# First cross attention of a Perceiver block: who places the queries, when the sums are turned, who adds the last of them, and when the output weights are fetched

### What does this kernel compute?

```python
def _L0_xattn_ref(x, y, Wq, bq, Wk, bk, Wv, bv, Wkv_dca, bkv_dca, qn_w, qn_b, kn_w, kn_b, kn_dca_w, kn_dca_b, Wo, bo):
    ...
    y_dca = y[:, -DCA:, :]
    y_main = y[:, :-DCA, :]
    ...
    q = _ln((x @ Wq + bq).reshape(b, s1, H, HD), qn_w, qn_b)
    kv = jnp.concatenate([y_main @ Wk + bk, y_main @ Wv + bv], axis=-1)
    kv = kv.reshape(b, s2, H, 2 * HD)
    k = _ln(kv[..., :HD], kn_w, kn_b)
    v = kv[..., HD:]
    qT = q.transpose(0, 2, 1, 3)
    ctx = _attn(qT, k.transpose(0, 2, 1, 3), v.transpose(0, 2, 1, 3))
    ctx = ctx.transpose(0, 2, 1, 3).reshape(b, s1, QDIM)
    ...
    ctx = ctx + DCA_WEIGHT * ctx_dca
    return ctx @ Wo + bo
...
x = x + _L0_xattn_ref(_layernorm(x, axis=-1), ctx_1024, ...)
```

### What does the change do?

- The queries are scaled and placed into the block-diagonal operand `qbd` by ScalarE, four activations for each half, in place of four VectorE operations.
- The sums of a half are turned, reduced and inverted at step 30 from its start, and the inverse spread and multiplied in at step 31; before, 29 and 30.
- Entries move: the values V3 to V9 and Vc, and in AHEAD the context turns Y00, Y10, Y11 and Y30, and the keys K000 and K021. The last sequence runs one step more.
- In the last sequence, the last six tiles are added to the sums by VectorE, one step after their subtraction; before, by GpSimd.
- Wo and bo are fetched during x0b, once the last context is turned, into the buffer `xn` of the enclosing program and a new tile; before, x0c fetched them at its start.

```diff
--- before.py
+++ after.py
@@ -314,14 +314,21 @@
         ctxT = st.sb("ctxT", [P, HG0, B * S])
         y = st.sb("y", [P, KT, DKV])
         y_loaded = st.sem("y_loaded")
+        wo, bo = c.xn, st.sb("bo", [P, D])
+        wo_loaded = st.sem("wo_loaded")
 
         def load_context(sp, row):
             sp.dma_start(y[:, 0:FULL, :], row[0:FULL * P].rearrange("(t p) n -> p t n", p=P)).then_inc(y_loaded, 16)
             sp.dma_start(y[0:TAIL0, FULL, :], row[FULL * P:MAIN0]).then_inc(y_loaded, 16)
 
         x0_queries_and_side_keys(nc, c, d, ps, qT, wkv, bk, kn, ctxT, load_context)
-        x0_main_attention(nc, c, d, ps, qT, wkv, bk, kn, ctxT, y, load_context, y_loaded)
-        x0_output(nc, c, d, ps, ctxT)
+        def load_output(sp):
+            sp.dma_start(wo[:, :, :], d["L0_xattn_Wo"].rearrange("(g p) n -> p g n", p=P)).then_inc(wo_loaded, 16)
+            sp.dma_start(bo[:, :], d["L0_xattn_bo"].rearrange("(a n) -> a n", a=1).partition_broadcast(P)
+                         ).then_inc(wo_loaded, 16)
+
+        x0_main_attention(nc, c, d, ps, qT, wkv, bk, kn, ctxT, y, load_context, y_loaded, load_output)
+        x0_output(nc, c, d, ps, ctxT, wo, bo, wo_loaded)
 
 
 def x0_queries_and_side_keys(nc, c, d, ps, qT, wkv, bk, kn, ctxT, load_context):
@@ -626,7 +633,7 @@
                     evacuate(g + 1)
 
 
-def x0_main_attention(nc, c, d, ps, qT, wkv, bk, kn, ctxT, y, load_context, y_loaded):
+def x0_main_attention(nc, c, d, ps, qT, wkv, bk, kn, ctxT, y, load_context, y_loaded, load_output):
 
 
 
@@ -636,6 +643,7 @@
 
     with Stage(nc, "x0b") as st:
         SLOTS, LAG_SUB, LAG_PV = 18, 15, 17
+        LATE = KT + 7
         COLS = H0 * S // 2
         GC = 4 * S
         chunks = [(0, 3), (3, 3), (6, 3), (9, 4)]
@@ -674,11 +682,11 @@
                 out.setdefault(int(n), []).append((what[0], *(int(x, 16) for x in what[1:])))
             return out
 
-        HERE = entries("0:T02 0:K030 1:K031 2:W03 3:T03 3:K100 4:K101 5:W10 5:V0 6:T10 6:K110 6:V1 7:K111 7:V2 8:W11 9:T11 "
-                       "9:K120 9:V3 10:K121 10:V4 11:W12 12:T12 12:V5 12:V6 13:K130 14:K131 15:W13 16:T13 16:V7 18:V8 19:V9 "
-                       "20:Va 21:Vb 22:Vc")
-        AHEAD = entries("11:Y00 13:Y01 16:K000 17:K001 17:Y10 17:Y11 18:W00 19:T00 19:K010 20:K011 21:W01 22:T01 22:Y20 "
-                        "22:Y21 23:K020 23:Y30 24:K021 24:Y31 25:W02")
+        HERE = entries("0:T02 0:K030 1:K031 2:W03 3:T03 3:K100 4:K101 5:W10 5:V0 6:T10 6:K110 6:V1 7:K111 7:V2 8:W11 8:V3 "
+                       "9:T11 9:K120 9:V4 10:K121 11:W12 11:V5 12:T12 12:V6 13:K130 14:K131 14:V7 15:W13 15:V8 16:T13 "
+                       "18:V9 20:Va 21:Vb 23:Vc")
+        AHEAD = entries("12:Y00 13:Y01 15:Y10 16:K000 16:Y11 17:K001 18:W00 19:T00 19:K010 20:K011 21:W01 22:T01 22:Y20 "
+                        "22:Y21 23:K020 24:K021 24:Y30 24:Y31 25:W02")
 
         def made_at(part, n):
             ahead = [] if part == "last" else AHEAD.get(n, [])
@@ -696,9 +704,9 @@
             put((0, e))
         for seq in range(B):
             part = "first" if seq == 0 else "last" if seq == B - 1 else "body"
-            for n in range(TILES + 18 if part == "last" else TILES):
-
-                for what, at in (("sums", 29), ("inverse", 30), ("maxima", 13)):
+            for n in range(TILES + 19 if part == "last" else TILES):
+
+                for what, at in (("sums", 30), ("inverse", 31), ("maxima", 13)):
                     f = half_at(part, n, at)
                     if f is not None:
                         put((what, 2 * seq + f))
@@ -741,6 +749,7 @@
                 for b in range(1, B):
                     sp.wait_ge(y_done, 8 * b)
                     load_context(sp, d["ctx_1024"][b])
+                load_output(sp)
 
             @block.tensor
             def _(pe):
@@ -835,7 +844,7 @@
                             mm = pe.transpose(ps[:, M_BANK, t * P:(t + 1) * P],
                                               rowmax[:, f % 2, t:t + 1].broadcast_to([P, P]), c.ident[:, :])
                         mm.then_inc(max_spread, 1)
-                    f = half_at(part, n, 29)
+                    f = half_at(part, n, 30)
                     if f is not None:
                         bank, nth = place["sums", 2 * seq + f]
                         pe.wait_ge(kv_free[bank], nth + 1)
@@ -844,7 +853,7 @@
                             mm = pe.transpose(ps[:, bank, t * P:(t + 1) * P], total[f % 2][:, t * P:(t + 1) * P], c.ident[:, :])
                         mm.then_inc(sum_flipped, 1)
                         pe.sem_inc(kv_full[bank], 1)
-                    f = half_at(part, n, 30)
+                    f = half_at(part, n, 31)
                     if f is not None:
                         bank, nth = place["inverse", 2 * seq + f]
                         pe.wait_ge(kv_free[bank], nth + 1)
@@ -919,7 +928,7 @@
 
                 def step(part, seq, n):
                     t = lagged(part, n, LAG_SUB)
-                    if t is not None and t % KT:
+                    if t is not None and t % KT and not (part == "last" and t >= LATE):
                         half, kt = (t % TILES) // KT, t % KT
                         m = size(kt)
                         src, old = ring[0:m, slot_of(seq, t), :], total[half][0:m, :]
@@ -957,13 +966,6 @@
                 v.tensor_scalar(headkn[:, :], headsum[:, :], kn[:, 1:2], None, ALU.mult).then_inc(ready, 1)
                 for bank in KV_BANKS:
                     v.sem_inc(kv_free[bank], 1)
-
-                def place_queries(seq, half):
-                    for j in range(4):
-                        rows = slice(32 * j, 32 * j + 32)
-                        v.tensor_scalar(qbd[rows, 2 * half:2 * half + 2, S * j:S * j + S],
-                                        qT[rows, 2 * half:2 * half + 2, seq * S:seq * S + S], kn[rows, 0:1], None, ALU.mult
-                                        ).then_inc(q_placed, 1)
 
                 def take(seq, e):
                     bank, nth = place[seq, e]
@@ -991,17 +993,7 @@
                         v.wait_ge(w_done, 8 * seq + (4 * half + j + 1))
                         v.sem_inc(kv_free[bank], 1)
 
-                place_queries(0, 0)
-
                 def step(part, seq, n):
-                    if n == 6:
-                        if part != "first":
-                            v.wait_ge(scored, TILES * seq)
-                        place_queries(seq, 1)
-                    if n == KT + 6 and part != "last":
-                        v.wait_ge(scored, TILES * seq + KT)
-                        place_queries(seq + 1, 0)
-
                     t = lagged(part, n, LAG_SUB)
                     if t is not None:
                         m = size(t % KT)
@@ -1010,8 +1002,16 @@
                             v.wait_ge(max_spread, 2 * seq + t // KT + 1)
                         v.wait_ge(kept, TILES * seq + (t + 1))
                         v.tensor_tensor(slot, slot, ps[0:m, M_BANK, :], ALU.subtract).then_inc(shifted, 1)
-
-                    f = half_at(part, n, 29)
+                    t = lagged(part, n, LAG_SUB + 1)
+                    if part == "last" and t is not None and t >= LATE:
+
+                        m = size(t % KT)
+                        v.wait_ge(exp_done, TILES * seq + (t + 1))
+                        v.wait_ge(summed, (KT - 1) * (2 * seq + 1) + (t % KT - 1))
+                        v.tensor_tensor(total[1][0:m, :], total[1][0:m, :], ring[0:m, slot_of(seq, t), :], ALU.add
+                                        ).then_inc(summed, 1)
+
+                    f = half_at(part, n, 30)
                     if f is not None:
                         inv = inverse[:, f % 2, :]
                         v.wait_ge(sum_flipped, 2 * seq + f + 3)
@@ -1128,7 +1128,24 @@
                 ins.then_inc(prepared, 1)
                 act.wait_ge(prepared, 2)
 
+                def place_queries(seq, half):
+                    for j in range(4):
+                        rows = slice(32 * j, 32 * j + 32)
+                        act.activation(qbd[rows, 2 * half:2 * half + 2, S * j:S * j + S],
+                                       qT[rows, 2 * half:2 * half + 2, seq * S:seq * S + S], ACT.Identity,
+                                       scale=kn[rows, 0:1]).then_inc(q_placed, 1)
+
+                act.wait_ge(ready, 1)
+                place_queries(0, 0)
+
                 def step(part, seq, n):
+                    if n == 6:
+                        if part != "first":
+                            act.wait_ge(scored, TILES * seq)
+                        place_queries(seq, 1)
+                    if n == KT + 6 and part != "last":
+                        act.wait_ge(scored, TILES * seq + KT)
+                        place_queries(seq + 1, 0)
                     f = half_at(part, n, 30)
                     if f is not None:
                         act.wait_ge(pv_done, TILES * seq + KT * f + KT)
@@ -1147,22 +1164,14 @@
```

(16 more changed lines are left out.)

### What did one profiled run look like?

One profiled execution on the slowest core, in us unless ns is written; L12 is line 12 of the kernel. 1 busy time (PEld: TensorE's weight loads), 2 busy tenths in 40 slices (PEclk: granted clock), 3 DMA queues, 4 the chain that ended last, 5 costly groups with the idle time before them and its releaser, 6 DMA issues. The chain is left out here.

```text
span 2599.4 us, 45868 instructions
## 1 busy us (share of the span) xinstructions
PE 2277.8 (88%) x16206; PEld 1809.3 (70%) x16212; DVE 1655.2 (64%) x2676; ACT 1182.7 (46%) x2172; POOL 1042.8 (40%) x724
## 2 busy tenths in 40 slices
PE   4598899989987699987997899999999998788866
PEld 2576677767765488875776688888888876566644
DVE  3457787778787333334532388878888883676763
ACT  1345555555554133322312476766677662333242
POOL 3157788878887000000110154555455560100230
PEclk9689999999997799997998999999999998899979
DMA  3000000000000211202313100000000001211200
GB/s 109 1 26 26 27 2 27 27 27 2 27 2 2 80 53 63 65 21 67 79 35 107 33 18 18 27 26 10 19 26 26 1 1 65 63 37 44 78 0 17
DMA packets 104280, 89.91 MB, mean 35 GB/s; under 512 B 32753, under 2 KB 82433, under 8 KB 104081
## 3 DMA queue, kind: packets, MB, share of 16 engines
q1 hardware_dynamic: 103792, 87.28, 11.0%
q0 software_dynamic: 288, 0.00, 0.0%
HBM read 86.22 MB, written 1.05 MB: 34 GB/s over the span
## 5 line engine op out<-in xcount | busy, mean ns | idle before, releaser
L2249 POOL TENSOR_TENSOR xT<-xT,x1b_ring 128x512 f32<-128x512 f32 (+1 forms) x176 | 249.2, 1416 | 211.8 <-ACT x1b_ring L2379 205.6
L914 POOL TENSOR_TENSOR x0b_krstd<-x0b_krstd,minus_half 128x24 f32<-128x24 f32 x64 | 269.4, 4209 | 101.8 <-DVE x0b_krstd L984 78.0
L934 POOL TENSOR_TENSOR xT<-xT,x0b_ring 128x512 f32<-128x512 f32 (+1 forms) x176 | 252.1, 1432 | 82.4 <-ACT x0b_ring L1143 72.4
L111 DVE TENSOR_TENSOR x1b_plo<-x1b_ring,x1b_phi 128x512 fp32r<-128x512 f32 (+1 forms) x208 | 221.1, 1063 | 5.2 <-issue 4.9
L1143 ACT ACTIVATE x0b_ring<-x0b_ring 128x512 f32<-128x512 f32 (+1 forms) x208 | 130.9, 631 | 188.6 <-DVE x0b_ring L1012 182.3
L2394 ACT ACTIVATE x1b_ring<-x_ps,x1b_keymask 128x512 f32<-128x512 f32 (+1 forms) x208 | 143.1, 688 | 132.9 <-DVE xT L2321 126.9
L1036 DVE TENSOR_TENSOR x0b_ring<-x_ps,x0b_krstd 128x512 f32<-128x512 f32 (+1 forms) x208 | 142.6, 686 | 76.2 <-PE x_ps L819 74.8
L116 PE MATMUL x_ps<-x1b_qy,x1b_yT 128*128 128x512 f32 (+1 forms) x416 | 175.9, 423 | 4.3 <-ACT x1b_ring L2394 2.9
L2321 DVE SCALAR_TENSOR_TENSOR xT<-x_ps,x1b_keymask,xT 128x512 f32<-128x512 f32 (+1 forms) x176 | 131.2, 746 | 58.3 <-PE x_ps L118 57.4
L116 PE MATMUL x_ps<-x1b_phi,x1b_yv 128*128 128x512 f32 (+1 forms) x416 | 165.9, 399 | 1.5 <-ACT x1b_out_sb L2361 1.5
L118 PE MATMUL x_ps<-x1b_qy,x1b_yT 128*128 128x512 f32 (+1 forms) x416 | 164.3, 395 | 0.0
(11 more groups left out here) (587 smaller groups left out, 5748.1 us busy)
## 6 DMA issues: line engine op xcount, KB each, us to landing
x_y<-in_ctx_dram SPq DMA_DIRECT2D x8, 1536.0 KB
x_y<-in_ctx_dram SPq DMA_DIRECT2D x24, 512.0 KB, 3.8
a_wn<-in_L_attn_W_Q_dram SPq DMA_DIRECT2D x16, 256.0 KB, 3.1
a_wn<-in_L_attn_W_K_dram SPq DMA_DIRECT2D x16, 256.0 KB, 3.5
a_wn<-in_L_attn_W_V_dram SPq DMA_DIRECT2D x16, 256.0 KB, 4.2
a_won<-in_L_attn_W_O_dram SPq DMA_DIRECT2D x16, 256.0 KB, 2.8
x1a_wq<-in_L_xattn_Wq_dram SPq DMA_DIRECT2D x4, 1024.0 KB, 11.5
x1c_wo<-in_L_xattn_Wo_dram SPq DMA_DIRECT2D x8, 512.0 KB, 7.3
```

The costliest lines, as they stand in the source:

```text
L111: return v.tensor_tensor(lo, exact, hi.bitcast(F32), ALU.subtract)
L914: ins = g_.tensor_tensor(r, r, c.minus_half[:, 0:8].unsqueeze(1).broadcast_to([P, whole, 8]), ALU.pow)
L934: g_.tensor_tensor(total[half][0:m, :], old, src, ALU.add).then_inc(summed, 1)
L2249: g_.tensor_tensor(total[half][0:m, :], old, src, ALU.add).then_inc(summed, 1)
```

### How long did it take before?

| | |
|---|---|
| median of 3 launches | 2612.16 us (2611.98 to 2613.95) |
| the profiled execution | 2601.18 us, span 2599.4 us |
| mean granted TensorE clock | 0.944 of full speed |
| busy: TensorE, VectorE, ScalarE, GpSimd | 88%, 64%, 46%, 40% of the span |
| memory traffic | 89.91 MB, mean 35 GB/s |
| first and last scores of x0b | 139.4 us, 815.5 us |
| output projection (x0c) | 858.5 to 874.4 us |

### What did the forecast say?

The prediction took TensorE as the limit between first and last scores, busy 77.5 of 85 us. Its terms, 17 + 3.5 + 5.5 = 26 us saved, gave 2586 us, range 2574 to 2598 us.

### Faster or slower?

The edit saved 1.6% of the run time.

| | before | after |
|---|---|---|
| median of the timed launches | 2613.05 us | 2569.16 us |
| ratio, 95% interval | | 0.9844 (0.9816 to 0.9872), about 41 us less |
| the profiled execution | 2601.18 us | 2568.98 us |
| first to last scores of x0b | 676.1 us | 645.5 us |
| last scores to the finished attended values | 36.8 us | 32.2 us |

The four stretches, taken from the profiled executions, add up to 735.8 us before and 695.8 us after, 40 us less. The first scores began 2.9 us later (142.3 us against 139.4 us), so x was complete 37 us sooner: at 838.1 us, not 875.2 us. The rest of the program, which the change does not touch, took 1724.3 us in the profiled execution before and 1729.1 us after. The medians differ by 44 us, the ratio makes it about 41. The profiled execution of before was also 12 us faster than the median of the timed ones.

What follows compares the result with a forecast made beforehand.

Steps and rivals of the forecast that it cites:

- the placing: First cross attention: placing queries costs VectorE 24.2 us in 450; half-idle ScalarE can take it, shortening other waits for VectorE; no separate amount.
- The two waits that were priced: First cross attention: TensorE waits for GpSimd's last add (8.4 us in 450) and VectorE's output scaling (5.7); 21 us over 676.
- the later turn and the new entries: First cross attention: turning sums later and moving entries should remove most of 21 us of TensorE gaps.
- the last sums on VectorE: End of the stage: six adds on VectorE end the chain 2.3 us sooner, an earlier subtraction gives 1 more; counted 3.5 us.
- the weights: Output projection: it waits 6.1 us for weights and bias; fetching them early removes 5.5 us.
- The other side: Scores: queries behind ScalarE's exponentials and crowded entries cost 16 halves 2 us each, 32 us; about 2635 us; slower: 0.03.
- the two terms for the end: End of stage and output projection: 3.5 us from VectorE's last adds, 5.5 us from fetching weights and bias early.
- the term for the long middle: Between first and last scores of the first cross attention: 17 us saved, with some gaps reappearing elsewhere.

### Why the forecast of a gain was right and its size was not

**What the time is made of.** The change took about 41 us off 2610 (ratio 0.9844, interval 0.9816 to 0.9872); the forecast was 26 us, 2586 us, with a lower end of 2574 us. The main cause is that the placing of the queries left VectorE. With that alone in the kernel before, the time between first and last scores fell from 676.1 to 658.2 us, 17.9 us, and the kernel's ratio was 0.9933; with only that undone in the changed kernel, the same stretch grew from 645.5 to 666.2 us, 20.7 us, and about half of the whole gain was gone (0.992).

**The step that failed: the placing was given no term of its own.** The forecast read it as 24.2 us of VectorE in 450, in bursts of about 2.3 us (its rows give 2.4), and said that moving it "shortens other waits for VectorE". But the 17 us of its sum came out of the 21 us of two waits it had named, of the sums for GpSimd's last add and of the context turns for VectorE, and it put no amount to the placing. VectorE was busy 68 of 85 us. It has room on average only. It works in order, and a burst holds up everything behind it. The timeline of the kernel before shows one:

```profile
415.30 3.16 DVE L964 TENSOR_SCALAR x0b_qbd<-x_qT,x_kn 32x128 f32<-32x128 f32 x4
...
415.72 0.30 PE L786 MATMUL x_ps<-ident,x0b_wsb 96*128 96x96 f32 x1
...
418.50 0.69 DVE L1012 TENSOR_TENSOR x0b_ring<-x0b_ring,x_ps 128x512 f32<-128x512 f32 x1
...
419.22 0.63 ACT L1143 ACTIVATE x0b_ring<-x0b_ring 128x512 f32<-128x512 f32 x1 [3.80 <-DVE x0b_ring L1012]
...
420.43 0.17 DVE L984 TENSOR_SCALAR x0b_krstd<-x_ps 128x24 f32<-128x24 f32 x1
...
420.71 0.44 PE L116 MATMUL x_ps<-x0b_yT,x_wkv 128*128 128x384 f32 x1 [1.23 <-DVEq L992]
```

VectorE places queries from 415.30 to 418.46 us. The subtraction behind it starts at 418.50, so ScalarE, which takes the exponential, has been idle 3.80 us. TensorE turned the deviations at 415.72, but VectorE reads them only at 420.43; until then the bank stays taken, and the next product (L116) waits for it, to 420.71 us, 1.23 us idle. Two runs show what is at fault. An idle burst of the same operations, added to VectorE in the changed kernel, cost 20.5 us of the stretch (645.5 to 666.0 us) with the queries still placed by ScalarE: so it is the time on VectorE at that place. And with the four operations put in four successive steps of the kernel before, the stretch fell by 12.9 us although the placing took VectorE 53.8 us and not 34.7: so the cost does not follow the amount of work. Only 5.7 of the 12.9 us are gaps of TensorE, against 11.8 of the 17.9 us when the placing left VectorE; the rest is TensorE's busy time, of which more below. How much of the 17.9 us is due to four operations standing in a row, and how much would come with any work there, is therefore open.

That a small operation can take so long belongs to this. The first two bursts, placed before GpSimd's first add into the sums, took 1.21 us each; the others took 2.2 to 3.2 us while the adds ran. Not just any work on GpSimd goes with it: during the second burst (154.86 us), which was as short as the first, GpSimd was raising small tiles to a power. The Trainium skill says in "SBUF — State Buffer", section "SBUF: two separate sides", that VectorE and GpSimd share a pair of SBUF ports, held by one of them for a whole instruction in some kinds of work; the growth from 1.21 us to as much as 3.17 us beside the adds agrees with that, though no run here took GpSimd's adds away to show it.

**The two waits that were priced.** They were there, 20.6 us over the whole stretch, and the sum took 17 us out of them for the later turn and the new entries. This term was too large. Together these two gave 9.9 us with the queries on VectorE (676.1 to 666.2) and 12.7 us with the queries on ScalarE (658.2 to 645.5). The wait of the sums for GpSimd's last add did go, but the turned sums then waited 5.7 us for a bank that VectorE hands back, and the turned maxima 11.3 us where it had been 8.4. The later turn is what counts: with the old entries and the queries on ScalarE, it gave 10.6 us (658.2 to 647.6). The new entries gave nothing that can be measured: with them undone, the ratio is 0.9829 (0.9796 to 0.9863) against 0.9844. They only close another 2.9 us of gaps. They do need the later turn: with the new entries kept and the turn put back a step, the stretch grew by 21.8 us, as much as with the placing put back, because the new entries with the early turn are 9.1 us slower than the old ones (667.3 against 658.2 us). So undoing one part at a time would overrate the turn; all four combinations of turn and entries were needed.

**TensorE's busy time, which the forecast did not count.** Of the 30.6 us saved between the scores, 25.5 us are gaps of TensorE; the rest is busy time that shrank with the same work. The kernel before shows how a gap can lengthen busy time, in windows of 2 us (TensorE's busy time, granted clock, DMA share, GB/s):

```profile
316.00:318.00 2.00, 0.17 (x2) 1.00 0.03 8
...
320.00:322.00 2.00, 2.00 (x23) 0.50 0.00 0
...
324.00:326.00 2.00, 2.00 (x10) 0.50 0.00 0
326.00:328.00 2.00, 1.97 (x37) 0.90 0.00 0
```

TensorE had waited 2.0 us for the sums and was busy 0.17 us of the first window. The granted clock then fell to 0.50, 1.2 GHz, and was back near full, 2.4 GHz, after 326 us. The same wait of 2.0 us one sequence later, at 405.9 us, was followed by no fall (granted clock 1.00 to 413 us), so this can't be priced wait by wait. Nor does it follow the sum of the gaps. In windows of 10 us, the clock was below 0.97 in eight windows before and in three after, but with the sums turned a step early in the changed kernel it was so in eleven, with gaps only 7.9 us longer than in the changed kernel and busy time 13.8 us longer, at a mean clock of 0.97 against 0.99. With the placing spread over four steps in the kernel before, gaps were 51.4 us, near the most, and busy time 611.8 us, the least of all. Which waits let the clock fall stays open, and so does how much of the 5.4 us of busy time the change would save again in another execution.

**The end of the stage.** The forecast counted 3.5 us for the last sums on VectorE and 5.5 us for the weights. From last scores to finished values 4.6 us went (36.8 to 32.2 us), and the wait for the weights fell from 6.15 to 0.3 us, 5.8 us. The reasoning held. The chain passed to VectorE when GpSimd's sixth add was done, as foreseen, and the six adds that had taken GpSimd 8.8 us (838.2 to 847.0 us) took VectorE 6.3 us (808.47 to 814.75 us). The weights were fetched even earlier than the account of the change has it: their transfer was issued at 633.4 us, right behind that of the last context, and not once that context was turned. Two costs were not counted. The projection took 1.1 us longer: TensorE came to it at half its clock in both kernels, but was back at full clock some 4 us into it before and some 6 us into it after (means over it 0.89 and 0.82). And the first scores came 2.9 us later, of which 1.3 us had arisen before this stage began and the rest lies in its preparation, where ScalarE places the first queries (1.67 us) ahead of its first copy of the context.

**The other side.** The forecast's way to a slower kernel was that queries behind ScalarE's exponentials hold up the scores. ScalarE had the room: it waited 91.1 us in 450 for VectorE's subtractions even with the placing, and scores wait for nothing of the queries in the trace after.

In short: the direction was right and the two terms for the end were about right; the term for the long middle was 17 us where the trace shows 30.6. Two errors stand in it, one against the other: the placing, put at nothing, brought 18 to 21 us, and the later turn with the new entries, put at 17 us, brought 10 to 13. That the forecast came within 15 us of the measured gain owes something to that luck. The Trainium skill says in "Perfetto Trace Analysis", section "Optimizing Scalar/DVE Operations", that where these engines are not saturated but cause bubbles on others, breaking up instructions may let work complete sooner. No instruction was broken up here; but setting the four placing operations apart, one to a step, is the same idea, and its 12.9 us agree with it. The move to ScalarE took 5 us more off the stretch in the profiled executions, which the whole times can't confirm.

### What carries over to other kernels?

An engine that is 80% busy and works in order has no room at the moment when something short and urgent stands behind something long. Price a burst by what stands behind it in its queue (here banks that the busiest engine waits for), over every time it occurs, and not by the engine's average load; here bursts that took VectorE 34.7 us in all, beside some 150 us in which it was idle, cost the limiting engine 18 to 21 us. If another engine can't take the work, put it one operation to a step: here the whole time fell about as much by that (ratio 0.9942) as by moving the work (0.9933).

Two waits that a trace names for an engine are not its gaps: here they were 20.6 of 57 us. Add up all the gaps of the limiting engine first, and ask of each part of a change which of them it touches, through which engines, and which wait takes the place of the one it removes.

### What did the runs show that was not expected?

- Four scalings of 32 x 128 on VectorE took 1.21 us before GpSimd's adds began, and up to 3.2 us beside them; one in each of four steps took 896 ns in the mean, and in four in a row 579 ns. Set apart, the four placed between 152 and 163 us, before the first add, took 0.27 to 0.35 us each; after it, three of each four took 0.97 to 1.32 us and one 0.28 us.
- ScalarE needs 399 ns for each of the same operations, beside GpSimd or not (395 to 403 ns over all 64).
- The same instructions of TensorE, between first and last scores, were busy 611.8 to 627.9 us in the eight kernels, by the granted clock (means of 0.97 to 0.99): a span of 16 us that does not follow the gaps. The kernel with the third shortest gaps (39.4 us) had the longest busy time.
